# Cross attentions: turns and steps at later places among the fills, and a check's arithmetic on another engine

**Profile.** How to read it: one execution, slowest core, us unless ns; L and a number is a source line. 1 busy time by engine, 2 the same in 40 slices (tenths; PEclk the granted TensorE clock), 3 DMA queues, 4 the chain that set the end, 5 groups by cost and what they waited for, 6 DMA issues and landing times.

```text
span 216.3 us, 3941 instructions; the slowest of 8 cores (214.5 to 216.3 us)
## 1 busy us (share of the span) xinstructions
PE 177.3 (82%) x1473; PEld 102.5 (47%) x1473; DVE 119.2 (55%) x327; ACT 132.7 (61%) x207; POOL 81.0 (37%) x191
## 2 busy tenths in 40 slices
PE   7999989989759989976849979786729989988774
PEld 2476566758449443423235753332315444433543
DVE  2367887752433987775114447751375987740132
ACT  7576686566254586764354668877535586775541
POOL 8038888159940123148604000849500322210000
PEclk9999999999985999997876988999667999999799
DMA  6802000049955000000000000026300000000000
GB/s 164 244 17 14 3 6 2 28 129 226 195 120 199 0 0 3 0 0 3 5 11 0 0 0 0 5 73 110 36 3 0 0 2 3 2 0 3 0 0 24
DMA packets 7298, 8.81 MB, mean 41 GB/s; under 512 B 3401, under 2 KB 5065, under 8 KB 7273
## 3 DMA queue, kind: packets, MB, share of 16 engines
q1 hardware_dynamic: 6137, 5.75, 10.9%
q0 software_dynamic: 992, 2.36, 5.4%
q10 hardware_dynamic: 144, 0.39, 0.5%
HBM read 7.48 MB, written 0.98 MB: 39 GB/s over the span
## 4 chain that ended last, share of the span: by engine, by line
PE 56%; DVE 24%; ACT 9%; issue 5%; POOL 4%; POOLq 0%; DVEq 0%
PE ps L659 10%; DVE mx L1373 7%; PE ps L616 5%; ACT probs L1125 4%; PE ps L949 3%; PE ps L589 3%; PE ps L811 3%; PE ps L471 2%; PE ps L768 2%; PE ps L604 2%; PE ps L713 2%; PE ps L817 2%; PE ps L627 2%; PE ps L894 2%; PE ps L789 1%
## 5 line engine op out<-in xcount | busy, mean ns | idle before, releaser
L1125 ACT ACTIVATE probs<-ps 128x1024 f32<-128x1024 f32 (+1 forms) x48 | 45.3, 952 | 15.0 <-PE ps L637 8.5
L1373 DVE TENSOR_REDUCE mx<-ps 128x1 f32<-128x512 f32 x64 | 40.5, 685 | 13.7 <-PE ps L589 13.7
L392 POOL CAST nat<-mx 128x4 bf16<-128x4 f32 x16 | 3.3, 206 | 56.6 <-DVE mx L1373 56.6
L589 PE MATMUL ps<-ks_c,qc 128*128 128x512 bf16 x64 | 21.7, 385 | 1.5 <-DVE mx L1373 0.8
L659 PE MATMUL ps<-probs,v_c 128*32 128x256 f32 x256 | 20.4, 403 | 1.2 <-ACT probs L1125 1.2
L616 PE MATMUL ps<-qc,ks_c 128*128 128x256 bf16 x128 | 20.0, 280 | 0.0
L1389 DVE RECIPROCAL rden<-ps 128x8 f32<-128x8 f32 x20 | 4.1, 205 | 27.3 <-PE ps L768 27.3
L471 PE MATMUL ps<-mask_qk,identb 128*128 128x512 bf16 x53 | 16.8, 476 | 0.0
L616 PEld LDWEIGHTS ps<-qc,ks_c 128*128 128x128 bf16 x128 | 11.7, 99 | 5.5 <-issue 2.0
L1116 ACT ACTIVATE qc<-ps 128x256 bf16<-128x256 f32 x16 | 6.1, 384 | 13.2 <-PE ps L713 13.2
L659 PE MATMUL ps<-probs,v_a 128*32 128x256 f32 (+1 forms) x192 | 11.1, 350 | 2.6 <-ACT probs L1125 2.4
(11 more groups left out here) (293 smaller groups left out, 397.8 us busy)
## 6 DMA issues: line engine op xcount, KB each, us to landing
chk<-ctx_all SPq DMA_DIRECT2D x1, 1344.0 KB, 17.1
ks_c<-parts_k_c POOLq DMA_DIRECT2D x8, 128.0 KB, 5.0
chk<-x_all SPq DMA_DIRECT2D x1, 1024.0 KB, 9.8
parts_k_c<-parts_ck POOLq DMA_DIRECT2D x2, 384.0 KB, 3.5
f2w<-w_f SPq DMA_DIRECT2D x1, 576.0 KB, 4.2
f1w<-w_f SPq DMA_DIRECT2D x1, 512.0 KB, 7.4
ks_c<-parts_k_c POOLq DMA_DIRECT2D x8, 64.0 KB, 6.9
wa<-w_a ACTq DMA_DIRECT2D x1, 384.0 KB, 4.1
```

Of the source, the lines that this page charges most:

```text
L589: return nc.tensor.matmul(o, pair_of(h)[base:base + n, qt * P:(qt + 1) * P], k_stack[k][base:base + n, h * SC:(h + 1) * SC], start=True, s ...
L1125: nc.scalar.activation(o[:, :, 0:n], slot[:, :, 0:n], ACT.Exp, scale=SCALE, bias=eps_col[:, 2:3] if c.kind == "hyper" else 0.0).then_inc(A ...
L1373: return nc.vector.tensor_reduce(mx[:, f:f + 1], src, AX.X, ALU.max, negate=True)
```

**Old kernel.**

| | before |
|---|---|
| time, median of 3 | 218.57 us (217.48 to 218.76) |
| the profiled execution's own time | 218.08 us |
| its span on the slowest core | 216.3 us (others 214.5 to 216.2) |
| PE busy | 177.3 us (82%) |
| DVE busy | 119.2 us (55%) |
| ACT busy | 132.7 us (61%) |
| POOL busy | 81.0 us (37%) |
| mean granted TensorE clock of that core | 0.921 |

**Computes.**

```python
x = x + causal_differential_attention(ln(x))     # 32 query heads of 8
x = x + cross_attention_0(ln(x), ctx)            # below
x = x + binarised_mlp(ln(x))                     # weights alpha * sign(w), alpha = mean |w| per row
x = x + hyperbolic_attention(ln(x))              # queries and keys with a time component
x = x + cross_attention_1(ln(x), ctx)            # as below, no clip, and an MLP in place of Wo
x = x + swiglu(ln(x))

# cross_attention_0: 16 heads of 8, 256 queries, 512 keys
q, k, v = heads(x @ Wq + bq), heads(ctx @ Wk + bk), heads(ctx @ Wv + bv)
attn = clip(einsum('bhqd,bhkd->bhqk', q, k) * 8 ** -0.5, -1e4, 1e4)
attn = softmax(attn)
attn = where(any(isnan(attn)), 1 / 512, attn)    # over all batches
x = einsum('bhqk,bhkd->bqhd', attn, v) @ Wo + bo
```

**Patch.**

- In both cross attentions the turn of a unit's maxima comes 1.2 fills later, and its steps too (`turn_at` 2.2 to 3.4, `lead` 4 to 5.2). As the warming products of c1's fills are counted by `lead`, they are issued at ten fills instead of eight.
- The flag's arithmetic goes from one block on VectorE behind the last maximum to small pieces on GpSimd, one behind the splits of units 0, 1, 2, 3 and 6. VectorE keeps one reduction, behind the maximum of fill 24.
- 21 products of the sum of squares stand ahead of c0's stacks instead of 33; the rest still follow the fills, four to each.
- ScalarE copies the alphas behind the copy of x, and a dummy square root stands where they were.
- Before the hyperbolic attention 15 warming products are issued instead of 10, and the last turn of its keys and queries comes one step later.

```diff
--- before.py
+++ after.py
@@ -56,8 +56,8 @@
 
 WARM = dict(a0=25, a1=18, c1=6)
 STACK_BANK = (1, 2, 3, 0)
-GRAMS = (0, 33, 4)
-NORM_WARM = dict(f1=5, a1=10, c1=8, f2=6)
+GRAMS = (0, 21, 4)
+NORM_WARM = dict(f1=5, a1=15, c1=8, f2=6)
 PIECE = 256
 
 
@@ -99,11 +99,11 @@
     c.unit_steps = c.unit_heads // c.hps
     c.unit_fills = 6 if kind == "causal" else 4
     c.fills = c.units * c.unit_fills
-    c.lead = 6 if kind == "causal" else 4
+    c.lead = 6 if kind == "causal" else 5.2
     c.turn_lag = 0.6
 
     c.pool_splits = kind == "cross"
-    c.turn_at = 2.2 if c.pool_splits else 1.2
+    c.turn_at = 3.4 if c.pool_splits else 1.2
     c.stack_groups = 4 if kind == "hyper" else 0
     c.early, c.batches = (6, 20) if kind == "causal" else (0, 0)
     return c
@@ -141,7 +141,7 @@
 
     at = [(float(f), ("fill", f)) for f in range(c.fills)]
     at += [(turn_key(c, i), ("max_turn", i)) for i in range(c.units)]
-    at += [(key, ("turns", g)) for g, key in enumerate((-2.0, -1.0, 1.9, 2.0003)) if c.kind == "hyper"]
+    at += [(key, ("turns", g)) for g, key in enumerate((-2.0, -1.0, 1.9, 3.00015)) if c.kind == "hyper"]
     at += [(0.4 + 0.85 * (b - c.early), ("batch", b)) for b in range(c.early, c.batches)]
     at += [(step_key(c, t), ("step", t)) for t in range(c.steps)]
     products, turns = product_steps(c)
@@ -1217,9 +1217,10 @@
             nc.scalar.activation(lam[:, 2:4], lam[:, 0:2], ACT.Exp).then_inc(prep["lam_exp"], 1)
             attention_act("a0")
             tail_act("a0")
-            alphas_act()
+            nc.scalar.activation(eps_col[:, 3:4], eps_col[:, 0:1], ACT.Sqrt)
             norm_act("c0")
             xT_act("c0")
+            alphas_act()
             split_query_act("c0")
             attention_act("c0")
             with act.If(loaded["act"] == 0):
@@ -1412,8 +1413,9 @@
                         take_max(k, i).then_inc(A["s_max"], 1)
                         if k == "a0" and r == 0 and i == 13:
                             lambda_coef()
-                        if k == "c0" and i == c.fills - 1:
-                            flag_dve()
+                        if k == "c0" and i == 24:
+                            dve.wait_ge(flag_of["gram"], 4)
+                            nc.vector.tensor_reduce(both[:, 0:2], diag[:, :, :], AX.X, ALU.add).then_inc(flag_of["gram"], 1)
                         if (i + 1) % c.unit_fills == 0 and not c.pool_splits:
                             dve.wait_ge(A["s_max"], f0 + i + 1)
                     elif what == "split":
@@ -1572,22 +1574,6 @@
                 dve.wait_ge(hyp["e"], 8)
 
                 nc.vector.tensor_tensor(x_res[:, :, 0], x_res[:, :, 0], T_(1), ALU.add).then_inc(late_norm["xn"], TILES)
-
-            def flag_dve():
-
-
-
-                dve.wait_ge(flag_of["gram"], 2)
-                link(nc.vector.tensor_tensor(diag[:, :, :], diag[:, :, :], ident.unsqueeze(1).broadcast_to([P, 2, P]), ALU.mult))
-                link(nc.vector.tensor_reduce(both[:, 0:2], diag[:, :, :], AX.X, ALU.add))
-                bq, bk, coef_ = cols[:, COL["c0q"]:COL["c0q"] + 1], cols[:, COL["c0k"]:COL["c0k"] + 1], lam[:, 0:1]
-
-                link(nc.vector.tensor_scalar(both[:, 1:2], both[:, 1:2], 1.1 * (D + 2), None, ALU.mult))
-                link(nc.vector.tensor_tensor(bounds[:, 0:1], bq, bq, ALU.mult))
-                link(nc.vector.scalar_tensor_tensor(both[:, 1:2], bounds[:, 0:1], 11.0, both[:, 1:2], ALU.mult, ALU.add))
-                for v in (bk, coef_):
-                    link(nc.vector.scalar_tensor_tensor(bounds[:, 0:1], v, v, bounds[:, 0:1], ALU.mult, ALU.add))
-                nc.vector.tensor_tensor(both[:, 0:1], both[:, 0:1], bounds[:, 0:1], ALU.add).then_inc(flag_of["both"], 1)
 
             def verdict_dve():
                 dve.wait_ge(flag_of["mm"], 1)
@@ -1803,6 +1789,28 @@
                 nc.gpsimd.tensor_tensor(w, w, t1, ALU.subtract).then_inc(prep["f1"], 1)
                 pool.wait_ge(prep["f1"], i + 1)
 
+            def flag_pool(u):
+
+                bq, bk, coef_ = cols[:, COL["c0q"]:COL["c0q"] + 1], cols[:, COL["c0k"]:COL["c0k"] + 1], lam[:, 0:1]
+                if u == 0:
+                    link(nc.gpsimd.tensor_tensor(bounds[:, 0:1], bq, bq, ALU.mult))
+                    link(nc.gpsimd.tensor_scalar(bounds[:, 2:3], bounds[:, 0:1], 11.0, None, ALU.mult))
+                if u == 1:
+                    link(nc.gpsimd.tensor_tensor(bounds[:, 1:2], bk, bk, ALU.mult))
+                    link(nc.gpsimd.tensor_tensor(bounds[:, 0:1], bounds[:, 0:1], bounds[:, 1:2], ALU.add))
+                    link(nc.gpsimd.tensor_tensor(bounds[:, 1:2], coef_, coef_, ALU.mult))
+                    link(nc.gpsimd.tensor_tensor(bounds[:, 0:1], bounds[:, 0:1], bounds[:, 1:2], ALU.add))
+                if u in (2, 3):
+                    pool.wait_ge(flag_of["gram"], u)
+                    nc.gpsimd.tensor_tensor(diag[:, u - 2, :], diag[:, u - 2, :], ident, ALU.mult).then_inc(flag_of["gram"], 1)
+                    pool.wait_ge(flag_of["gram"], u + 1)
+                if u == 6:
+                    pool.wait_ge(flag_of["gram"], 5)
+                    link(nc.gpsimd.tensor_scalar(both[:, 1:2], both[:, 1:2], 1.1 * (D + 2), None, ALU.mult))
+                    link(nc.gpsimd.tensor_tensor(both[:, 1:2], both[:, 1:2], bounds[:, 2:3], ALU.add))
+                    nc.gpsimd.tensor_tensor(both[:, 0:1], both[:, 0:1], bounds[:, 0:1], ALU.add).then_inc(flag_of["both"], 1)
+                    pool.wait_ge(flag_of["both"], 1)
+
             def split_maxima(k):
                 c, A = cfg[k], att[k]
                 f0, _, _, u0 = counts(k, 0)
@@ -1811,6 +1819,8 @@
                     pool.wait_ge(A["s_max"], f0 + c.unit_fills * (u + 1))
                     split_pair_max(pool, nc.gpsimd, A, c, u, u0 + u + 1)
                     pool.wait_ge(A["m_split"], 4 * (u0 + u + 1))
+                    if k == "c0":
+                        flag_pool(u)
 
             link(nc.gpsimd.memset(nat[:, :, :, :].rearrange("p j c s -> p (j c s)").bitcast(F32), 0.0))
             link(nc.gpsimd.memset(ks_a0[64:P, :].bitcast(F32), 0.0))
```

**Predicted.** Between the two cross attentions one serial chain was taken to set the end. Gains 1.3 + 0.9 + 2.35 + 1.2 + 1.4 + 1.2 + 0.3 = 8.65 us, off 218.57, gave 209.9 us, range 207.6 to 213.4.

**Effect.** The edit saved 3.4% of the run time.

| | before | after |
|---|---|---|
| time, median of 4 runs | 218.66 us (217.48 to 218.84) | 211.06 us (210.56 to 211.26) |
| ratio | | 0.966, 95% interval 0.963 to 0.969 |
| span on the slowest core | 216.3 us | 209.4 us (others 208.2 to 209.2) |
| PE / DVE / ACT / POOL busy | 177.3 / 119.2 / 132.7 / 81.0 us | 172.7 / 116.9 / 132.5 / 83.5 us |
| mean clock of that core | 0.921 | 0.950 |

The account below looks back on a forecast made before the run.

Parts of the forecast that it names:

- 1.3 us for ScalarE's order: Ahead of the first cross attention: table load earlier under TensorE's work and alpha copies behind x save 1.3 us.
- 2.35 us for the wait: End of the first cross attention: flag arithmetic on GpSimd cuts TensorE's 2.81 us wait to 0.46, saving 2.35 us.
- 1.2 us for the clock behind it: Behind the first cross attention's last turn: staying busy avoids the stretch at clock 0.50, saving 1.2 us.
- check products 0.9 us: Ahead of the first cross attention's stacks: twelve fewer sum-of-squares products give 1.3 us, about 0.9 not needed to cover query splitting.
- later places 1.4 us: Fill loops of both cross attentions: later turns use TensorE's idle time, at most 1.4 us; half taken, 0.7 in each.
- warming products 1.2 us: Ahead of the hyperbolic attention: five more lift the key projection from clock 0.61 towards 1, saving 1.2 us.
- the turn of hyperbolic keys 0.3 us: Hyperbolic attention: moving one turn of its keys gives about 0.3 us.

**Why the prediction was right, and which of its steps missed.**

The forecast was 209.9 us, from 207.6 to 213.4; the kernel took 211.06 us. The sum had 8.65 us of gain and 7.6 came. Three terms held in cause and about in size: 1.3 us for ScalarE's order, 2.35 us for the wait and 1.2 us for the clock behind it. The others did not: check products 0.9 us (0.7 seen, for another reason), later places 1.4 us (0.5 seen), warming products 1.2 us (nothing on the median core), the turn of hyperbolic keys 0.3 us (0.7 seen). That the total came within 1.2 us is in part luck, as a term that was too small and time that no term had (below) made up for some of those that were too large.

Below, a fill is one block of scores, a step the products of one head behind it, and the last turn is TensorE's turn of the last row maxima of an attention, which its last steps need. The flag says whether clip and NaN can matter.

**The main cause: VectorE's flag arithmetic, ahead of a normalisation, held TensorE's last turn back, and TensorE then ran at half its clock.** VectorE's timeline in the kernel before, from the last maximum to the normalisation that the turn waits for:

```profile
94.77 0.69 DVE L1373 TENSOR_REDUCE mx<-ps 128x1 f32<-128x512 f32 x1 [0.75 <-PE ps L589]
95.38 0.41 DVE L1581 TENSOR_TENSOR sq<-sq,wa 128x256 f32<-128x256 f32 x1
...
98.36 0.16 DVE L1590 TENSOR_TENSOR both<-both,bounds 128x1 f32<-128x1 f32 x1
98.44 0.20 DVE L1389 RECIPROCAL rden<-ps 128x8 f32<-128x8 f32 x1
98.68 0.22 DVE L1403 TENSOR_TENSOR o_all<-ps,rden 128x64 f32<-128x64 f32 x1
```

The arithmetic fills the 3.1 us from 95.38 to 98.52, and the turn runs at 99.05. Moving that arithmetic to GpSimd alone, in the kernel before, took 1.45% of the time (ratio 0.9855, 0.981 to 0.991), 3.2 us, nearly half of the gain. The last turn of the first cross attention came 2.35 us behind the last fill instead of 4.70, and the stretch behind the turn took 10.7 us instead of 12.3. The forecast of 2.35 us less wait was the difference to the second attention, which has the same list without the flag, and held to the hundredth (2.81 to 0.46 us). The 1.2 us forecast for the clock became 1.3 in the changed kernel and 1.6 with the flag moved alone. The clock: TensorE was idle for 2.81 us, a stretch 2 us later had a granted clock of 0.50 (1.2 GHz), and with the wait gone the 8 us behind the turn had 1.00 (2.4 GHz). That the clock and not the wait sets the length of that stretch shows between cores: with the flag left on VectorE and only the part ahead of the attention changed, all eight cores waited 2.8 us; two kept 1.00 and took 10.7 and 10.8 us, the six at 0.50 took 12.0 to 12.5. The Trainium skill, TensorE: Matmul & The Clock Gate, Part 1, says that the clock follows how busy the engine has been recently, at these two levels; the traces agree.

**Ahead of the first cross attention: 1.3 us forecast for the order of ScalarE's work, and 0.9 us for twelve check products.** Both changes alone gave ratio 0.991 (0.988 to 0.994), 2.0 us. The first term is exact: the query projection starts 1.33 us earlier behind the first attention's tail, since the square root no longer stands behind two alpha copies and a table load of 1.28 us. The Trainium skill, ScalarE: Activation LUTs, What ACT_TABLE_LOAD costs, measures about 1283 ns for the load and adds a drain of 1380 ns. The load agrees; no such drain shows here, as in the kernel before the load began 0.02 us behind the end of the copy ahead of it, and the root 0.01 us behind the end of the load. For the second term this step failed: it had the twelve products outlast the splitting of the query, and at the full clock they don't. With all 33 check products ahead of the stacks and only the flag moved, the median core needed 3.59 us from the query projection to the stacks; with 21 products 3.58. The check products cost something only where the clock had fallen. In the profile before that was so in the projection on five of the eight cores, behind an idle time of 2.22 us, and there the stretch took 3.93 to 4.54 us (4.54 on the profiled core). With x earlier the idle time is 0.90 us and the clock was 1.00 on all eight cores. So what was gained there, 0.7 us on the median core up to the first fill, may come from the shorter idle time, or in part from the execution that was profiled: the kernel with the flag moved alone, which is the same up to there, showed the same 0.7 us on its median core. The two changes weren't run apart.

**Later turns and steps: forecast 0.7 us in each cross attention, measured 0.5 and 0. This step failed.** The argument was that TensorE was idle for up to 1.4 us among the fills, and that the step left behind the last fill would run while the last split was awaited. Half of it held: the fills did get shorter, 24.35 to 23.00 us and 24.37 to 23.23. But that is about what had been moved out from among them: one turn (0.11 us) and one step (0.53 us of scores and 0.57 of value products from start to start), 1.2 us, now stand behind the last fill. There the last turn's wait in the second attention was only 0.46 us; 0.37 of it was filled, 0.23 us more went into waiting for ScalarE, and the last turn came 1.07 us later behind the last fill. And a new wait had appeared which the forecast didn't look for: a turn of maxima also waits until the normalisation of the last output turn has read the bank, and VectorE's list had that normalisation behind the maximum of fill 26. TensorE, which now issued fills 26 and 27 ahead of the turn, stood for 0.97 and 1.03 us. With the normalisation put ahead of that maximum the fills took 22.1 and 22.0 us, 0.9 and 1.2 us less, and the kernel took 209.73 us (ratio 0.961 instead of 0.966). With the places taken back the second attention was as long as with the change, 26.67 against 26.65 us from first fill to last turn, and the kernel took 212.04 us. So the later places were worth their 0.7 us and more, had VectorE's list been moved with them: 1.4 and 1.2 us less from first fill to last turn than at the old places.

**Five more warming products ahead of the hyperbolic attention: forecast 1.2 us, measured 0 on the median core.** The term was mis-sized, twice. The clock of 0.61 that it rested on was the profiled core's; the median core took 7.55 us from the projection to the stacks, before and after. And the twelve f32 products of the projection take 2.45 us at a clock of 1.00, against 2.83 on the profiled core before, where it was 0.61, so even that core had only 0.4 us to gain. Eight of the twelve read their weights rearranged, and four products of that kind took 1.04 us at 0.50 and 0.94 at 1.00.

**One turn of keys and queries a step later: forecast 0.3 us, measured 0.7.** From the first scores to the output projection the median core took 13.88 us, and 14.59 with this and the warming products taken back. The warming products stand ahead of that stretch, and the stretch where they act did not change, so the 0.7 us is put down to the turn; the two weren't run apart. Why is only argued: the scores of the fourth step no longer stand behind the turn, which waited 0.26 us for VectorE's copies in the profile before, while ScalarE stood idle for 0.90 us ahead of the next exp.

The terms that were seen in stretches come to 3.9 us for the first cross attention, 2.0 ahead of it, 0.7 and 0.1 for the hyperbolic and the second cross attention: 6.7 of 7.6 us. The rest isn't assigned to a part of the change. The stretch from the second attention's output projection to the end took 14.20 us instead of 15.18 on the median core, 0.4 less in the mean of the cores, with a higher clock on more of them; the one from the first attention's output projection to the hyperbolic projection took 16.37 instead of 16.00.

**What to carry to other kernels.**

Small operations on an engine that is far from busy can set the pace when they stand in its list ahead of one that another engine awaits; here the same place in a twin stage without them gave the price, a wait of 0.46 us against 2.81. When one engine's list is shifted, look at what it waits for at the new places, and shift the lists of those engines too: here 0.2 fills in VectorE's list were worth 1.1 to 1.3 us. Work on the engine that is full isn't removed by moving it: compare the wait that it is to fill (0.46 us) with its length (1.2 us). Look at all cores before a term rests on a clock: the 0.61 here was one core's, and the same program took 3.94 and 3.59 us for the same stretch in two executions.

**What the runs showed of the hardware.**

- The same idle time of TensorE can leave the clock up or be followed by a lower one. Behind 2.22 us ahead of the query projection it was 0.50 in the projection on five of the eight cores and 1.00 on three; behind 0.90 us at the same place it was 1.00 on all eight. Behind 2.81 us of idle time in the kernel before, four score products took 0.60 us right behind the turn and 1.04 about 3 us later.
- Some f32 products hardly gain from the clock. Windows over four of the query projection (L565), whose moving operand `w_q` is read in the order (d h) to (h d), so with a stride, and over four plain ones of the same size (L789): the first in the kernel before at clock 0.50, then both after at 1.00.

```profile
63.81:64.85 1.04, 1.04 (x4) 0.95 (x5) 0.00 (x0) 0.00 (x0) 0.00 (x0) 0.50 0.63 97
```

```profile
62.40:63.34 0.94, 0.94 (x4) 0.82 (x5) 0.00 (x0) 0.60 (x2) 0.00 (x0) 1.00 0.00 0
...
58.66:59.20 0.54, 0.54 (x4) 0.54 (x5) 0.00 (x0) 0.00 (x0) 0.54 (x1) 1.00 1.08 235
```

The rearranged ones take 1.04 us at the half clock and 0.94 at the full one; the plain ones 0.54 at the full one and 1.01 at the half (before, in the hyperbolic tail). The hyperbolic projection has eight of the first kind and four of the second: 2 x 0.94 + 0.54 = 2.4 us, and 2.45 was measured. That the stride is the reason wasn't tried.

- GpSimd's operations on one column took 0.19 to 0.23 us, its 128x128 f32 product 0.45 us. VectorE's in the old block took 0.15 to 0.77, 3.1 us for the block. In the changed kernel GpSimd still stood idle for 0.3 to 2.8 us ahead of the splits of the first cross attention, and the fills were at most 0.2 us longer with the pieces there.
